# Recurrent layer with cross attention: v's high and low parts stacked in adjacent partitions, one 64-row broadcast matmul in place of two of 32 rows

**Trace summary.** The page is one execution under the profiler, slowest core; times in us unless marked ns, Lnnn a source line. Parts: engine busy times, 40 slices in busy tenths (PEclk is TensorE's granted clock), DMA queues, the critical chain, the costliest instruction groups (busy, mean ns, idle before and its releaser), DMA issues. The chain is left out here.

```text
span 3657.4 us, 61273 instructions
## 1 busy us (share of the span) xinstructions
PE 3289.6 (90%) x19456; PEld 2384.3 (65%) x19456; DVE 2491.2 (68%) x4614; ACT 1190.2 (33%) x3342; POOL 1342.0 (37%) x1383
## 2 busy tenths in 40 slices
PE   4899999999999999999986588888888699999999
PEld 3566656656666566566653366666666499999998
DVE  3999999989989898899885355555565443333333
ACT  1122222222222222222221366666666432222221
POOL 1645444544544454445432244444344200000000
PEclk8899999999999999999997799999999799999999
DMA  3000000000000000000001311111111110000000
GB/s 128 1 13 19 19 12 8 19 19 19 1 19 19 19 1 18 19 19 1 13 12 58 110 42 42 46 37 39 47 41 35 50 33 35 35 35 35 35 35 29
DMA packets 70497, 110.87 MB, mean 30 GB/s; under 512 B 13376, under 2 KB 22336, under 8 KB 70304
## 3 DMA queue, kind: packets, MB, share of 16 engines
q1 hardware_dynamic: 70304, 108.40, 8.8%
HBM read 83.22 MB, written 25.17 MB: 30 GB/s over the span
## 5 line engine op out<-in xcount | busy, mean ns | idle before, releaser
L605 POOL TENSOR_TENSOR st<-st,r_ 128x512 f32<-128x512 f32 x512 | 680.1, 1330 | 1000.5 <-DVE st L591 1000.5
L591 DVE TENSOR_TENSOR_SCAN st<-w_,kv 128x512 f32<-128x512 f32 x512 | 778.6, 1523 | 0.3
L397 PE MATMUL bank<-x,W 128*128 128x256 f32 x2048 | 543.6, 412 | 2.0 <-ACT r_ L458 2.0
L397 PEld LDWEIGHTS bank<-x,W 128*128 128x128 f32 x2048 | 392.6, 202 | 110.8 <-issue 42.7
L1292 POOL TENSOR_SCALAR sc<-sc,rden 128x256 f32<-128x256 f32 x512 | 254.8, 510 | 442.8 <-DVE rden L1265 442.8
L575 DVE TENSOR_TENSOR kv<-bank,k_ 128x510 f32<-128x510 f32 x512 | 343.5, 673 | 78.9 <-PE bank L517 65.7
L517 PEld LDWEIGHTS bank<-vhi,toall 32*128 32x128 f32 x1024 | 184.3, 186 | 322.8 <-issue 145.8
L517 PE MATMUL bank<-vhi,toall 32*128 32x256 f32 x1024 | 310.4, 333 | 91.8 <-DVE kv L575 91.8
L1632 DVE CAST glh<-gl 128x256 fp32r<-128x256 f32 x256 | 76.6, 299 | 415.1 <-ACT gl L1622 415.1
L1246 DVE CUSTOM_DVE_ANT_0 sc<-bank,mneg 128x256 f32<-128x256 f32 x512 | 195.5, 419 | 203.7 <-PE bank L1203 188.8
L1275 ACT ACTIVATE sc<-sc,nmx 128x256 f32<-128x256 f32 x512 | 255.4, 501 | 131.7 <-DVE nmx L1256 126.9
(11 more groups left out here) (176 smaller groups left out, 6827.7 us busy)
## 6 DMA issues: line engine op xcount, KB each, us to landing
W<-in_w_b SPq DMA_DIRECT2D x12, 1024.0 KB, 9.0
x_t<-in_x SPq DMA_DIRECT2D x16, 512.0 KB, 3.7
x<-in_x SPq DMA_DIRECT2D x16, 512.0 KB, 4.0
scratch<-xk SPq DMA_DIRECT2D x16, 512.0 KB, 2.8
h_in<-scratch SPq DMA_DIRECT2D x16, 512.0 KB, 3.6
cx<-in_ctxt SPq DMA_DIRECT2D x16, 512.0 KB, 3.9
hb<-scratch SPq DMA_DIRECT2D x16, 512.0 KB, 3.6
scratch<-hb SPq DMA_DIRECT2D x16, 512.0 KB, 2.8
```

The costliest lines, as they stand in the source:

```text
L397: last = pe.matmul(bank[:, half * T:(half + 1) * T], W[:, wt, i, c * 128:(c + 1) * 128], x5[:, g, i, :], start=(i == 0), stop=(i == EC - 1))
L591: dve.tensor_tensor_scan(st[:, n % NRING].rearrange("p c t -> p (c t)"), w_[:, par, two, :].rearrange("p c t -> p (c t)"), kv[:, n % NKV]. ...
L605: pool.tensor_tensor(st[:, n % NRING], st[:, n % NRING], r_[:, par, 2 * cp:2 * cp + 2, :], ALU.mult).then_inc(S_POOL.sem, 1)
```

**Timings so far.**

| what | value |
|---|---|
| median of 3 runs | 3671.02 us (3663.82 to 3675.39) |
| profiled execution | 3659.22 us, span 3657.4 us |
| mean granted TensorE clock | 0.953 |
| PE (TensorE matmul) busy | 3289.6 us, 90% |
| PEld (weight load, overlaps PE) busy | 2384.3 us, 65% |
| DVE (VectorE) busy | 2491.2 us, 68% |
| ACT (ScalarE) busy | 1190.2 us, 33% |
| POOL (GpSimd) busy | 1342.0 us, 37% |

**Computes.**

```python
r = (x5[:, :, 3] @ Wr.T).reshape(b, l, H, S)
k = (x5[:, :, 0] @ Wk.T).reshape(b, l, H, S)
v = (x5[:, :, 2] @ Wv.T).reshape(b, l, H, S)

def step(s, rkvw):
    r_t, k_t, v_t, w_t = rkvw
    a = k_t[:, :, :, None] * v_t[:, :, None, :]
    out = jnp.einsum('bhk,bhkd->bhd', r_t, u * a + s)
    return (a + w_t[:, :, :, None] * s, out)
...
_, outs = jax.lax.scan(step, s0, xs)
```

**Patch.** vhi and vlo become buffers of one chunk. After vlo is written, the sync engine issues eight transfers inside SBUF per chunk (32 partitions x 256 values each), which put the 32 high rows and the 32 low rows of the same d side by side in a new tile vhl: 64 adjacent partitions, two such blocks on the partitions and two along the free axis. The broadcast is then one matmul of 64 rows for each of the two chunks, with the same 0/1 matrix (its rows repeat every 32). The wait of ScalarE and VectorE for the last batch's broadcasts moves to the sync engine; ScalarE instead waits for the transfers of the chunk before, and TensorE for those of its own chunk. Some small tiles move into columns of one tile to make room, and the load of s0 for batch 0 is issued earlier.

```diff
-        vhi = sb(ca, "vhi", [128, EC, T], F32R)
-        vlo = sb(ca, "vlo", [128, EC, T], F32R)
+        vhi = sb(ca, "vhi", [128, T], F32R)
+        vlo = sb(ca, "vlo", [128, T], F32R)
+        vhl = sb(ca, "vhl", [128, 2, EC, T], F32R)
...
+        def sp_shift(sp, b, c):
+            sp.wait_ge(P_DVE.sem, P_DVE.count(b, f"vlo{c}"))
+            alone(sp, passed)
+            if later(b):
+                sp.wait_ge(S_PE.sem, S_PE.count(b - 1, f"v{8 * c + 7}"))
+                alone(sp, passed)
+            for j in range(4):
+                for part, v in enumerate((vhi, vlo)):
+                    at = 64 * (j % 2) + 32 * part
+                    sp.dma_start(vhl[at:at + 32, j // 2, c, :].bitcast(F32), v[32 * j:32 * (j + 1), :].bitcast(F32)).then_inc(v_in, 16)
...
             act.activation(v_[:, c, :], PB[1][:, 0:T], ACT.Copy).then_inc(P_ACT.sem, 1)
-            if later(b):
-                act.wait_ge(S_PE.sem, S_PE.count(b - 1, f"v{8 * c + 7}"))
-            act.activation(vhi[:, c, :], PB[1][:, 0:T], ACT.Copy).then_inc(P_ACT.sem, 1)
+            if c or later(b):
+                act.wait_ge(v_in, 128 * (EC * b + c))
+            act.activation(vhi[:, :], PB[1][:, 0:T], ACT.Copy).then_inc(P_ACT.sem, 1)
...
             dve.wait_ge(P_ACT.sem, P_ACT.count(b, f"vhi{c}"))
-            if later(b):
-                dve.wait_ge(S_PE.sem, S_PE.count(b - 1, f"v{8 * c + 7}"))
-            dve.tensor_tensor(vlo[:, c, :], v_[:, c, :], vhi[:, c, :].bitcast(F32), ALU.subtract)\
+            dve.tensor_tensor(vlo[:, :], v_[:, c, :], vhi[:, :].bitcast(F32), ALU.subtract)\
...
             if n % 8 == 0:
-                pe.wait_ge(P_DVE.sem, P_DVE.count(b, f"vlo{i}"))
-            rows = slice(32 * j, 32 * (j + 1))
+                pe.wait_ge(v_in, 128 * (EC * b + i + 1))
+            rows = slice(64 * (j % 2), 64 * (j % 2) + 64)
             for m in range(2):
-                for part, v in enumerate((vhi, vlo)):
-                    last = pe.matmul(VBK[n % 2][:, m * T:(m + 1) * T], toall[rows, 2 * cp + m, :], v[rows, i, :],
-                                     start=(part == 0), stop=(part == 1))
+                last = pe.matmul(VBK[n % 2][:, m * T:(m + 1) * T], toall[rows, 2 * cp + m, :], vhl[rows, j // 2, i, :],
+                                 start=True, stop=True)
```

More of the change, by code:

```diff
@@ L100, in build @@
         tohead = sb(ca, "tohead", [128, EC, 128])
-        mhalf = sb(ca, "mhalf", [128, TJ])
+        mhalf = small[:, 2:4]
         x_t = sb(ca, "x_t", [128, TJ, E])
@@ L104, in build @@
         mv = sb(ca, "mv", [128, TJ, 2])
-        ve = sb(ca, "ve", [128, TJ])
-        rstd = sb(ca, "rstd", [128, TJ])
+        ve = small[:, 4:6]
+        rstd = small[:, 6:8]
         pr1 = sb(ca, "pr1", [128, EC])
@@ L136, in build @@
         mv2 = sb(ca, "mv2", [128, TJ, 2])
-        ve2 = sb(ca, "ve2", [128, TJ])
-        rstd2 = sb(ca, "rstd2", [128, TJ])
+        ve2 = small[:, 8:10]
+        rstd2 = small[:, 10:12]
         pr2 = sb(ca, "pr2", [128, EC])
@@ L162, in build @@
         x1_in = sem("x1_in")
+        v_in = sem("v_in")
         saved = sem("saved")
@@ L843, in build @@
             0: [("P_zk", 0, 3), ("S_end", -1), ("X_xx", 1)], 1: [("P_vr", 0, 3, 0), ("N", -1), ("N_out", -1)],
-            2: [("P_vr", 0, 3, 1), ("P_low", 0, 3)], 3: [("N_affine", -1), ("X_hid", 1), ("N_gate", -1)],
+            2: [("P_vr", 0, 3, 1), ("P_low", 0, 3), ("P_shift", 0, 3)], 3: [("N_affine", -1), ("X_hid", 1), ("N_gate", -1)],
             4: [("X_mix", 1, 0), ("G", 0, 0, 0)], 5: [("G", 0, 0, 1), ("G_out", 0, 0)], 6: [("wo", -1, 0, 0)],
@@ L849, in build @@
             15: [("k_turn", -1, 0)], 16: [("X_mix", 1, 4), ("k_turn", -1, 1), ("P_vr", 1, 0, 0), ("k_shift", -1)],
-            17: [("P_vr", 1, 0, 1), ("P_low", 1, 0), ("k_xk", -1), ("k_xr", -1)], 18: [("P_vr", 1, 1, 0)],
[1 row of a table removed]
+            17: [("P_vr", 1, 0, 1), ("P_low", 1, 0), ("P_shift", 1, 0), ("k_xk", -1), ("k_xr", -1)], 18: [("P_vr", 1, 1, 0)],
[1 row of a table added]
             22: [("fk", -1, 1, 0), ("X_stat", 2)], 23: [("fk", -1, 1, 1)], 24: [("fr", -1, 0, 0), ("X_norm", 2)],
@@ L854, in build @@
             27: [("X_turn", 2), ("fv", -1, 0, 0)], 28: [("fv", -1, 0, 1), ("X_shift", 2)], 29: [("P_vr", 1, 2, 0)],
-            30: [("P_vr", 1, 2, 1), ("P_low", 1, 2)], 31: [("fv", -1, 1, 0), ("fv", -1, 1, 1)],
+            30: [("P_vr", 1, 2, 1), ("P_low", 1, 2), ("P_shift", 1, 2)], 31: [("fv", -1, 1, 0), ("fv", -1, 1, 1)],
         }
@@ L891, in phase_a @@
                 if b:
+                    do("s0", 0)
                     do("proj_in", 0)
@@ L899, in phase_a @@
                         do("P_low", 0, int(step[2]))
-                    do("s0", 0)
+                        do("P_shift", 0, int(step[2]))
                     do("s0c", 0)
@@ L1798, in _ @@
                 sp.dma_start(dst, src).then_inc(mix_in, 16)
-            phase_a(sp, {"x": sp_x, "loads": sp_loads, "s0": sp_s0, "x1": sp_x1, "save": sp_save, "first_b": sp_first_b})
+            phase_a(sp, {"x": sp_x, "loads": sp_loads, "s0": sp_s0, "P_shift": sp_shift, "x1": sp_x1, "save": sp_save, "first_b": sp_first_b})
             end_a(sp)
```

**Outcome.** Faster: a run takes 1.7% less time than it did.

The changed kernel took 3603.34 us (median of 4 runs, 3598.76 to 3609.88) beside 3670.47 us before: ratio 0.9831, 95% interval 0.9811 to 0.9852, some 62 us by the ratio and 67 us between the medians. The forecast was 3633 us. The recurrence itself, from the first scan to the last, became 62.9 us shorter: 1876.2 us before, 1813.3 us after (first and last start in us). It began 7.7 us later, and what follows it, which the change does not touch, took 5.8 us longer in this execution.

The account below looks back on a forecast made before the run. TensorE and VectorE, both nearly full in the recurrent phase, were taken to bound the kernel. A bit under half of VectorE's 84 us idle behind TensorE, 38 us, comes off 3670.47 us: 3633 us, range 3596 to 3664 us.

Parts of the forecast that it names:

- TensorE gets back 0.23 us per element: Recurrent phase: two of four matmuls broadcasting v removed, saving some 0.23 us per element, 120 us of TensorE over 512 elements.
- VectorE gains about 38 us of its waits: Recurrent phase: VectorE idles 84 us behind TensorE before kv and L355 over 512 elements; a bit under half returns, 38 us.
- The other idle times stay: Recurrent phase: the 84 us limit on VectorE's gain assumed its idle times other than before kv and L355 stay unchanged.
- The waits come in few slots, and only there a matmul counts: Slots with projections beside the broadcast: TensorE lags by over 0.23 us; in other slots it only waits longer for kv's banks.
- An idler TensorE is granted a lower clock: Rival, TensorE in recurrence: clock 0.90 makes 190 us per 200 us some 7% longer, time near 3700 us; slower given 0.08.
- The transfers and ScalarE's wait for them cost nothing: 512 transfers of 32 KB, DMA share only 0.05; ScalarE may stall some us at chunks 0 and 1; no cost put.

**Why the prediction was right in direction and too small.**

The main cause of the 62 us is two things that the change does at once. Two broadcast matmuls fewer per element, at the old 32 rows and without any transfer, gave 42 us (3624.2 us, ratio 0.9886). Broadcasting over 64 rows in place of 32 gave 25 us more: with nothing else changed, 64 rows against 32 took 3596.4 against 3624.2 us without the transfers and 3603.3 against 3626.9 us with them. In both pairs TensorE's granted clock fell less often with 64 rows, 26 and 25 times in the recurrence beside 35 and 34, and was 0.945 to 0.952 over the kernel beside 0.938 to 0.941; the broadcast itself takes 0.43 us with either. The transfers and the waits around them cost some 4 us, which is within the noise. 42 + 25 - 4 is 63 us. The two parts depend on each other: with four matmuls per element, 64 rows and the transfers together gave 4.5 us, within the noise (3662.0 beside 3666.5 us), and from there two matmuls fewer gave 58 us.

- *TensorE gets back 0.23 us per element.* Right: the broadcast took 0.66 us before (four matmuls from 709.96, the next work at 710.62) and takes 0.43 us after. Issuing the two 64-row matmuls twice took the gain away (3662.0 beside 3666.5 us), so it does not come from the waits that were moved to the sync engine.
- *VectorE gains about 38 us of its waits before kv, the product of k and the broadcast v, and before the shifted x.* The size came out, in part by luck. These two waits fell by 39 us (65.7 to 36.2 and 18.6 to 9.1 us). But with two 32-row matmuls and nothing else changed they fell by 28 us (to 41.5 and 14.5 us); the rest came with the rows, which the forecast did not count.
- *The other idle times stay.* This is the step that failed. The waits before the reciprocal of the group norm and before zv, a product in the same recurrence, fell by another 21.6 us (35.1 to 19.9 and 15.8 to 9.4 us). The forecast counted the matmuls and gave no price to their rows. With two matmuls of 32 rows the wait before zv fell to 10.2 us, but that before the reciprocal stayed at 33.4 us in 16 batches; with two of 64 rows it was 19.2 us in 8 batches, with no transfers in either. It lies just behind the start of a batch, where TensorE waits for VectorE. There the clock fell to its lower level in each of the batches 1 to 14 with 32 rows, and in six of them with 64.
- *The waits come in few slots, and only there a matmul counts.* The first half is right, the second is not. Four matmuls only in the 17 elements around which VectorE hardly waits, and four only in the other 15, took 3631.5 and 3630.7 us: each lost about half. TensorE waits for a bank only some 60 times in 512 elements; between these places it runs almost without a gap, so a matmul anywhere in the stretch delays the slot in which VectorE finally waits. In both runs the clock also fell at the start of each of these 14 batches, so the two halves are not a clean price of the matmuls.
- *An idler TensorE is granted a lower clock.* The rival was real, but in one form only: with two 32-row matmuls the clock over the kernel was 0.938 to 0.941, beside 0.948 to 0.954 with four, and the kernel was still 42 us faster. With 64 rows it is 0.947 to 0.952, so in the change itself this cost is almost paid back. The forecast's price for it, near 3700 us, does not follow from its own rows: 7% of 190 us is 13 us in 200 us, and the 0.23 us saved in each of the some 53 elements there is 12 us, so a clock of 0.90 would have brought the kernel back to about its time before. Many falls to the lower level begin at the start of a batch or in its slots 18 to 22, around TensorE's waits. The Trainium skill, "TensorE: Matmul & The Clock Gate", Part 1, says that "the default state is throttled, and activity releases the throttle"; those falls agree. Nine of the 26 falls in the recurrence before the change do not show it: they came some 64 us into a batch, with no gap over 0.1 us on TensorE in the 10 us before.
- *The transfers and ScalarE's wait for them cost nothing.* Nearly right. ScalarE waits 67.8 us for them, up to 4.4 us at a time, and the recurrence was as long with the transfers as without (1813.3 and 1812.6 us with 64 rows). What they cost, some 4 us, can lie in the later start of the first scan: 95.8 to 100.8 us in the five traces with transfers, 91.6 to 94.8 us in the three without.

Not settled: why the clock fell less often with 64 rows, and what the lower level costs. The runs show that the rows do it when two matmuls are issued in every element; two kernels with 64 rows and four matmuls in a part of the elements still had the fall at the start of each of those 14 batches. With four matmuls in every element, 64 rows also halved the time at the lower clock (46 us against 102 us from 200 to 1848 us, worked out from the granted clock in windows of 2 us), yet the kernel was only 4.5 us faster than before. With two matmuls and the transfers, 113 us against 183 us were worth 24 us.

**What to carry to other kernels.**

Where two engines are both nearly full and wait for each other through a few buffers, look for the places where the feeding engine truly idles. Here TensorE idled for a bank 60 times in 512 elements, and matmuls added only where VectorE hardly waited cost as much (28 us) as those added where it waited (27 us). When matmuls with few rows are merged into one with more rows, cost it twice: the instructions saved (42 us here), and what the rows do to the granted clock (25 us went with them here), which has to be read from windows around the places where it falls and not from the mean. Rearranging partitions by small transfers inside SBUF many slots ahead of their use was almost free here: 512 of 32 KB cost some 4 us, within the noise.

**What was not expected of the hardware.**

With two broadcast matmuls in every element, the granted TensorE clock went with the number of rows of the matmuls and not only with how long TensorE was busy. At the same start of a batch, with the same 1.74 us wait and the same 14.26 us of busy TensorE in 16 us, the granted clock was 0.89 with broadcasts of 32 rows and 1.00 with 64, and eight 128-row projection matmuls behind them took 3.66 us or 1.99 us. After such short waits, 1.5 to 2.5 us, it fell in 8 of 8 batches with 32 rows and in none of 8 with 64, with the transfers and without; at waits of 3.8 to 5.3 us it fell in 6 of 6 with either. This also held where 32 of the 64 rows had zeros as weights. Over most of the recurrent phase (200 to 1848 us) TensorE spent 177 and 183 us at its lower level of 1.2 GHz with two broadcasts of 32 rows, 132 and 113 us with two of 64, 102 us with four of 32 and 46 us with four of 64.

The rows are not the whole of it. With four 64-row matmuls in a part of the elements only, the clock fell after all eight short waits as well. And one stretch of the same instructions, without a gap over 0.1 us on TensorE, had a fall in 14 batches of one such run and in none of the run with four 64-row matmuls everywhere.
